# One latent transpose for keys and values, an expert pick in three pieces, and the stack's read-back ahead of the maxima

### Which function is being tuned?

```python
xn = _layernorm(x, axis=-1)
x = x + _L0_attn_ref(xn, Wq, bq, Wk, bk, Wv, bv) + _L0_ffn_ref(xn, ...)
...
def mla_attention(x, Wq, Wdkv, Wuk, Wuv, Wo, ln_g, ln_b):
    q = (x @ Wq.T).reshape(b, t, N_HEADS, HEAD_DIM).transpose(0, 2, 1, 3)
    latent = layernorm(x @ Wdkv.T, ln_g, ln_b)          # 64 values
    k = (latent @ Wuk.T).reshape(...)
    v = (latent @ Wuv.T).reshape(...)
    q, k = apply_rope(q), apply_rope(k)
    scores = jnp.where(causal, einsum('bhqd,bhkd->bhqk', q, k) / sqrt(HEAD_DIM), -inf)
    return einsum('bhqk,bhkd->bhqd', softmax(scores), v)... @ Wo.T
def moe(x, gate_w, gate_b, W1, b1, W2, b2):
    top = jnp.argmax(x @ gate_w.T + gate_b, axis=-1)     # one of 4 experts
    ...
```

### What was edited?

The normalised latent of both halves of a sequence (128 tokens x 64 each) is put side by side and transposed once; ScalarE applies the layer norm's scale and bias in the copy out, and keys and values come from one product for each half, on rows 0 to 63 and 64 to 127 of TensorE. The pooling of landmarks writes 32 rows for each half. The pick of the expert and the place are cut in pieces and put elsewhere in VectorE's step, with the matmul `rank_` moved along; several small products and copies change places. GpSimd scatters both halves late in its step. SyncE issues the first half of the stack ahead of `spread_m(s, 0)`.

```diff
             def stack_qk(b, p, g):
                 if g == 0:
                     sp.wait_ge(qk_saved, SAVES * (b + 1))
-                else:
-                    sp.wait_ge(exp_filled, past(12 * (b - 1)))
+                sp.wait_ge(exp_filled, past(12 * (b - 2) + 6 * (g + 1)))
...
# SyncE, step
                 if there(s + 1):
                     save_qk(s + 1, (r + 1) % 2)
+                if there(s + 1):
+                    stack_qk(s + 1, (r + 1) % 2, 0)
                 if there(s):
                     spread_m(s, r % 2, 0)
                 if there(s + 1):
-                    stack_qk(s + 1, (r + 1) % 2, 0)
                     stack_qk(s + 1, (r + 1) % 2, 1)
...
# GpSimd, step
                 if there(s + 1):
+                    rope_k(s + 1, g_)
                     soft_k(s + 1, g_)
-                    rope_k(s + 1, g_)
...
                 if there(s + 2):
                     yln_pow(s + 2, f)
+                if there(s - 3):
+                    scatter_waits(s - 3, 0)
+                    scatter(s - 3, w, 0)
+                    scatter_waits(s - 3, 1)
+                    scatter(s - 3, w, 1)
+                if there(s + 2):
                     rope_q(s + 2, f)
...
# ScalarE
+            def kv_copy(b, p, i):
+                act.wait_ge(kv_filled, 2 * b + 2)
                 act.wait_ge(krope_ready, past(2 * (b - 1)))
                 act.wait_ge(pv_filled, past(2 * (b - 3)))
+                for t, bank in ((1, m1), (0, m0)):
+                    copy(kraw[p][:, t, :], bank[:, 0:D]).then_inc(k_ready, 1)
+                    copy(head_slots(vals[i][:, t, :, :], 0, HD),
+                         bank[:, D:2 * D].rearrange("p (j i d) -> p j i d", i=2, d=HD)).then_inc(v_ready, 1)
+            def latT_copy(b, p):
+                act.wait_ge(latT_filled, b + 1)
+                act.activation(latT[p][:, :], m0[:, 0:P], ACT.Identity, scale=ln_g[:, 0:1], bias=ln_b[:, 0:1]).then_inc(latT_ready, 1)
...
                 if there(G):
-                    k_copy(G, g_)
-                    v_copy(G, (r + 1) % 4)
+                    kv_copy(G, g_, (r + 1) % 4)
                 early_exp(3)
+                if there(G):
+                    soft_exp(G, g_, 1)
+                early_exp(4)
                 if there(A):
                     evac(A, mT_filled, mT_ready, mT[1][:, :], m1h[0:PARTS * HG * T, 0:P], 2, 1)
-                early_exp(4)
...
+                late_exp(4)
                 if there(M):
                     evac(M, mT_filled, mT_ready, mT[0][:, :], m1h[0:PARTS * HG * T, 0:P], 2, 0)
-                late_exp(4)
...
                 if there(M):
                     exp_chunk(M, 0, 2)
-                if there(F_):
-                    soft_exp(F_, f, 1)
...
# VectorE, step
-                if there(W):
-                    place(W, w)
                 if there(F_):
                     ln_scalars(F_, f)
...
                 reduce(0, 4)
+                if there(W):
+                    pick_rest(W, w)
                 reduce(0, 5)
...
                 reduce(1, 0)
+                if there(W):
+                    place(W, w)
...
+                if there(G):
+                    landmark_out(G, g_, (r + 1) % 4)
                 reduce(1, 1)
...
+                if there(W):
+                    place_rest(W, w)
...
# TensorE
-                for t in range(T):
-                    ins = pe.transpose(m0[:, t * P:(t + 1) * P], lat[p][:, t, :], ident[:, :])
-                ins.then_inc(latT_filled, 1)
+                pe.transpose(m0[:, 0:P], lat[p][:, :, :].rearrange("p t l -> p (t l)"), ident[:, :]).then_inc(latT_filled, 1)
+            def kv_(b, p):
                 pe.wait_ge(latT_ready, b + 1)
                 pe.wait_ge(l0_ready, 2 * b)
+                pe.wait_ge(mT_ready, past(2 * b - 3))
+                for t, bank in ((1, m1), (0, m0)):
+                    rows_ = slice(t * L, (t + 1) * L)
+                    mm(bank[:, 0:2 * D], latT[p][rows_, :], wkv[rows_, :]).then_inc(kv_filled, 1)
...
             def oT_(b, p):
                 pe.wait_ge(o_ready, 2 * b + 2)
-                pe.wait_ge(slot_ready, past(5 * b - 3))
...
             def mT_(b, g):
                 if g == 0:
-                    pe.wait_ge(mid_ready, upto(b + 2, B))
+                    pe.wait_ge(l0_ready, upto(2 * b + 4, 2 * B))
                 elif isinstance(b, int) and b + 2 >= B:
                     pe.wait_ge(l0_ready, 2 * B)
                 else:
-                    pe.wait_ge(v_ready, b + 3)
+                    pe.wait_ge(v_ready, 2 * (b + 2) + 1)
...
-                    mm(m1[:, 0:D], pool4[:, t, :], kh[p][:, t, :], start=(t == 0), stop=(t == T - 1))
+                    landmarks = slice(t * L // T, (t + 1) * L // T)
+                    mm(m1[landmarks, 0:D], pool4[:, t, landmarks], kh[p][:, t, :])
...
                 chunk(0, 0)
                 exps(0, 3)
+                chunk(0, 1)
+                exps(0, 4)
                 if there(A):
                     mT_(A, 1)
-                if there(W):
-                    rank_(W, w)
-                chunk(0, 1)
-                exps(0, 4)
                 vals_(0, 0)
-                if there(G):
-                    eqT_(G, g_)
                 if there(O):
                     oT_(O, o_)
                 chunk(0, 2)
+                if there(G):
+                    eqT_(G, g_)
...
                 if there(G):
                     mid_(G, g_)
+                if there(W):
+                    rank_(W, w)
                 chunk(1, 0)
                 exps(1, 3)
                 if there(F_):
                     projA(F_, f, 0)
-                if there(M):
-                    mT_(M, 0)
+                if there(G):
+                    l0_(G, g_)
                 if there(A):
                     pvT_(A, 0)
                 chunk(1, 1)
                 exps(1, 4)
                 vals_(1, 0)
+                if there(M):
+                    mT_(M, 0)
                 if there(F_):
                     projA(F_, f, 1)
-                if there(G):
-                    l0_(G, g_)
```

More of the change, by code:

```diff
@@ L63, in build @@
         wb = sb("wb", [P, D + L])
-        wkv = sb("wkv", [L + 1, 2 * D])
-        ln_g = sb("ln_g", [L, 1])
-        ln_b = sb("ln_b", [L, L + 1])
+        wkv = sb("wkv", [P, 2 * D])
+        ln_g = sb("ln_g", [P, 1])
+        ln_b = sb("ln_b", [P, 1])
         n1w = sb("n1w", [P, 1])
@@ L104, in build @@
         yln = two("yln", [P, T])
-        lat = two("lat", [P, T, P])
-        latT = two("latT", [L + 1, S])
+        lat = two("lat", [P, T, L])
+        latT = two("latT", [P, P])
         kraw = two("kraw", [P, T, D])
@@ L209, in build @@
         moe_loaded = sem("moe_loaded")
-        bias_ready = sem("bias_ready")
         x_loaded = (sem("x_loaded0"), sem("x_loaded1"), sem("x_loaded2"), sem("x_loaded3"))
@@ L229, in build @@
         latT_ready = sem("latT_ready")
-        k_filled = sem("k_filled")
-        v_filled = sem("v_filled")
+        kv_filled = sem("kv_filled")
         pvs_ready = sem("pvs_ready")
@@ L285, in build @@
         bias_ready_v = sem("bias_ready_v")
-        lnb_filled = sem("lnb_filled")
         gate_filled = sem("gate_filled")
@@ L405, in _ @@
                 sp.dma_start(t[tuple(slice(None) for _ in t.shape)], dram[n]).then_inc(w_loaded, 16)
-            sp.dma_start(wkv[0:L, :], dram["wkv"]).then_inc(w_loaded, 16)
+            sp.dma_start(wkv[:, :], dram["wkv"]).then_inc(w_loaded, 16)
             load_x(1, 1)
@@ L472, in rope_k @@
             def rope_k(b, p):
-                pool.wait_ge(k_ready, b + 1)
+                pool.wait_ge(k_ready, 2 * b + 2)
                 pool.wait_ge(qrope_ready, 2 * b + 2)
@@ L523, in step @@
                 if there(s + 1):
+                    rope_k(s + 1, g_)
                     soft_k(s + 1, g_)
-                    rope_k(s + 1, g_)
-                if there(s - 3):
-                    scatter_waits(s - 3, 0)
                 if there(s + 2):
                     ln_pow(s + 2, f)
-                if there(s - 3):
-                    scatter(s - 3, w, 0)
                 if there(s + 1):
                     parts(s + 1, g_)
-                if there(s - 3):
-                    scatter_waits(s - 3, 1)
                 if there(s - 2):
                     finish(s - 2, o_, (r - 2) % 4)
-                if there(s - 3):
-                    scatter(s - 3, w, 1)
-                if there(s - 2):
                     finish_row(s - 2, o_, (r - 2) % 4)
@@ L601, in copy @@
                 return act.activation(dst, src, ACT.Copy, scale=scale)
-            def k_copy(b, p):
-                act.wait_ge(k_filled, b + 1)
+            def kv_copy(b, p, i):
+                act.wait_ge(kv_filled, 2 * b + 2)
                 act.wait_ge(krope_ready, past(2 * (b - 1)))
-                copy(kraw[p][:, :, :], m0[:, 0:S].rearrange("p (t n) -> p t n", t=T)).then_inc(k_ready, 1)
-            def v_copy(b, i):
-                act.wait_ge(v_filled, b + 1)
```

(79 more changed lines are left out.)

### What did one profiled run look like?

One profiled execution on the slowest core, in us unless ns is written; L12 is line 12 of the kernel. 1 busy time (PEld: TensorE's weight loads), 2 busy tenths in 40 slices (PEclk: granted clock), 3 DMA queues, 4 the chain that ended last, 5 costly groups with the idle time before them and its releaser, 6 DMA issues. The chain is left out here.

```text
span 512.7 us, 14201 instructions
## 1 busy us (share of the span) xinstructions
PE 437.2 (85%) x4597; PEld 330.8 (65%) x4597; DVE 338.2 (66%) x1121; ACT 298.9 (58%) x866; POOL 284.4 (55%) x428
## 2 busy tenths in 40 slices
PE   0576899999999999999999999999988820999993
PEld 0255676776776666776776666776756510999993
DVE  4436778686878778686878778686776332566662
ACT  0243566666766666666766666666645611777871
POOL 4255455646557574846557574846523331477774
PEclk9997999999999999999999999999999965899997
DMA  7615434234251524244252524234251323333330
GB/s 199 128 28 121 110 81 107 74 77 131 50 147 46 128 75 107 77 94 130 52 135 58 129 74 108 80 81 121 50 143 30 105 103 82 96 99 105 106 87 18
DMA packets 42604, 48.31 MB, mean 94 GB/s; under 512 B 8833, under 2 KB 35526, under 8 KB 42028
## 3 DMA queue, kind: packets, MB, share of 16 engines
q1 hardware_dynamic: 36828, 37.71, 29.4%
q0 software_dynamic: 2656, 6.31, 3.5%
q10 hardware_dynamic: 3056, 3.48, 3.1%
HBM read 31.73 MB, written 15.55 MB: 92 GB/s over the span
## 5 line engine op out<-in xcount | busy, mean ns | idle before, releaser
L864 DVE TENSOR_REDUCE nmax<-ps_max 128x2 f32<-128x512 f32 (+1 forms) x192 | 130.3, 686 | 76.6 <-PE ps_max L1128 75.0
L644 ACT ACTIVATE prob<-ps_exp 128x512 f32<-128x512 f32 x192 | 114.9, 600 | 60.3 <-PE ps_exp L1128 59.9
L1128 PE MATMUL ps_max<-kst,qst 128*128 128x128 bf16 (+1 forms) x768 | 76.2, 221 | 6.4 <-DMA kst<-k_parts 5.3
L1128 PE MATMUL ps_exp<-qst,kst 128*128 128x128 bf16 (+1 forms) x768 | 75.1, 219 | 0.2 <-DMA qst<-mT 0.2
L1128 PE MATMUL ps_pv<-prob,vals 128*32 128x128 f32 (+1 forms) x1024 | 67.9, 338 | 0.0
L1128 PEld LDWEIGHTS ps_max<-kst,qst 128*128 128x128 bf16 (+1 forms) x768 | 57.4, 100 | 13.7 <-DMA kst<-k_parts 6.2
L442 POOL TENSOR_TENSOR kh<-eqk,sk 128x256 f32<-128x256 f32 x16 | 9.8, 614 | 87.4 <-DVE sk L854 87.4
L1128 PEld LDWEIGHTS ps_exp<-qst,kst 128*128 128x128 bf16 (+1 forms) x768 | 55.0, 98 | 3.1 <-issue 0.4
L518 POOL DMA_INDIRECT by_expert<-rows,slot_u x32 | 33.7, 1052 | 29.0 <-DVE slot_u L940 24.0
L1128 PE MATMUL ps_max<-mask,ident 128*128 128x150 bf16 (+1 forms) x192 | 48.2, 251 | 0.0
L1128 PE MATMUL ps_exp<-mask,ident 128*128 128x150 bf16 (+1 forms) x192 | 48.2, 251 | 0.0
(11 more groups left out here) (176 smaller groups left out, 1039.8 us busy)
## 6 DMA issues: line engine op xcount, KB each, us to landing
qst<-q_parts SPq DMA_DIRECT2D x96, 96.0 KB
kst<-k_parts SPq DMA_DIRECT2D x96, 96.0 KB
tile_in<-by_expert SPq DMA_DIRECT2D x35, 128.5 KB, 2.1
q_parts<-part SPq DMA_DIRECT2D x16, 192.0 KB
k_parts<-part SPq DMA_DIRECT2D x16, 192.0 KB
x_in<-in_x SPq DMA_DIRECT2D x16, 128.0 KB, 2.3
q_parts<-part SPq DMA_DIRECT2D x16, 128.0 KB
prob<-in_w SPq DMA_DIRECT2D x2, 1024.0 KB, 4.8
```

Source lines behind the costliest of these rows:

```text
L644: act.activation(dst, src, ACT.Exp).then_inc(exp_ready, 1)
L864: dve.tensor_reduce(dst, src, axis=AX.X, op=ALU.max, negate=True).then_inc(max_read, 1)
L1128: return pe.matmul(o_, lhsT, rhs, start=start, stop=stop)
```

### How long did it take before?

| what | before |
|---|---|
| median of 3 runs | 513.82 us (513.73 to 517.06) |
| the profiled execution's own time | 514.44 us |
| span of the profile | 512.7 us |
| busy: TensorE / VectorE / ScalarE / GpSimd | 85% / 66% / 58% / 55% |
| one steady step: from one transpose of the group 1 maxima to the next (200.62 to 223.69 us) | 23.07 us |
| TensorE busy in 110 to 320 us | 200.86 of 210 us |
| seven DMA issues of half a stack on SyncE (215.91 to 218.64 us) | 2.73 us |
| landing of a load of x, median | 2.1 us |

### What was expected?

TensorE bounds today's 23.07 us step; afterwards a loop through SyncE's read-back and spread, summing to 23.4 to 24.8 us. At some 23.65 over 14 or 15 steps it costs 8 us, ends unchanged: 521 us, range 502 to 531.

### Did it help?

Slower: a run takes 5.0% more time than it did.

| what | before | after |
|---|---|---|
| median of 4 runs each | 515.32 us (513.73 to 517.06) | 546.7 us (539.09 to 549.64) |
| ratio, 95% interval | | 1.0496 (1.0414 to 1.0578) |
| the profiled execution's own time | 514.44 us | 539.09 us |
| span of the profile | 512.7 us | 537.3 us |
| mean of ten steps, from the sixth to the sixteenth q transpose | 23.08 us | 23.84 us |

The change made the kernel about 5% slower. Two of the four executions of the changed kernel (549.53 and 549.64 us) count as a slower state and are left out of the ratio, so it is less than the ratio of the medians.

What follows compares the result with a forecast made beforehand.

Steps and rivals of the forecast that it cites:

- slower by over 1%: Whole kernel: the outcome given chance 0.48, against 0.32 for faster by over 1% and 0.2 for within 1%.
- The loop: Steady step: exponent matmul, q transpose, saves, read-back ahead of spread on SyncE, back to exponent matmul; 23.4 to 24.8 us.
- the way to the q transpose: Loop term, from the exponent matmul to the next step's q transpose: 9.29 less 1.1, so 8.2 us.
- the saves landed: Loop term, from the saves' issue end until they land: 2.1 (the x load's median) to 3.55 us.
- the spread took 2.85 us to land: Loop term, landing of the group 0 maxima's spread before the exponent matmul: forecast at about 2.0 us.
- The ends are unchanged: First and last steps: no change in cost; the loop costs 8 us over 14 or 15 steps only.
- The gain: TensorE's steady step: about 1.2 us less from both idles, one latent transpose and some pooling columns, to 21.9 us.
- The two idles: TensorE, before the transposes of the maxima (0.53 us) and of the attention output (0.35 us): the change removes both.
- the product for keys and values: TensorE's step: streams as many columns as before, so no saving was forecast.
- The other way that the prediction named: Saves and spread land sooner with scatters moved away; loop below TensorE's 21.9 us, 15 steps times 1.2 give 496 us.

### Why was the prediction wrong on the size, and right on the way?

The prediction gave 521 us, at most 531, and held slower by over 1% for likeliest, at 0.48; measured were 546.7 us, 1.0496 times before (1.0414 to 1.0578).

**The main cause.** SyncE issues both transfers in one queue, and the change put the read-back of the next sequence's parts (seven issues, 2.71 us) ahead of the spread of the group 0 maxima, and moved the transpose of these maxima behind the landmark output on TensorE. The exponent matmul, which needs the spread, then waited 25.0 us in all for it, against 0.2 before. With the spread alone taken off SyncE's queue and issued by ScalarE the kernel took 520.39 us (1.0114 times before); with order and transpose both put back, and all else still changed, it took 512.65 (0.9934). With only the order put back it took 535.78, with only the transpose 542.02; the changed order alone, put into the kernel before, gave 567.98. So the shared queue is the main cause, and the changed kernel has no free order on it: the read-back ahead delays the spread, and the spread ahead delays the read-back, as long as the maxima come late.

**The loop was right.** The prediction summed a loop from the exponent matmul to the transpose of the next q, its parts, their saves, the read-back, the spread and back to the exponent matmul, 23.4 to 24.8 us and likeliest 23.65. Measured in one step were 7.76 + 7.60 + 1.79 + 2.71 + 0.73 + 2.85 = 23.44 us, and eight of the last thirteen steps take 23.4 to 23.9; the mean of the last ten, with one that has a stretch at half clock, is 23.84. That the sum came out so near is partly luck, for its terms were off in opposite ways: the way to the q transpose took 7.76 us, not 8.2; the saves landed in 1.79 us, not 2.1 to 3.55; and the spread took 2.85 us to land among the stack's reads, not 2.0, a figure for which no row was given.

**"The ends are unchanged" failed.** The prediction charged the loop to 14 or 15 steady steps and held that the first and last steps cost as before. This is the step that broke the sum. The profiled execution is 24.6 us longer. The third q transpose and the sixteenth, before and then after, and two waits for the spread outside the steady part:

```profile
68.16 0.41 PE L1175 MATMUL m<-ident,qrot 128*128 128x128 f32 x2 [0.34 <-POOL krot L442]
...
366.26 0.41 PE L1175 MATMUL m<-ident,qrot 128*128 128x128 f32 x2 [0.57 <-POOL krot L442]
```

```profile
66.00 0.61 PE L1127 MATMUL ps_exp<-qst,kst 128*128 128x128 bf16 x4 [3.66 <-DMA qst<-mT]
...
74.95 0.44 PE L1170 MATMUL m<-ident,qrot 128*128 128x128 f32 x2
...
384.43 0.44 PE L1170 MATMUL m<-ident,qrot 128*128 128x128 f32 x2
...
399.91 0.52 PE L1127 MATMUL ps_exp<-qst,kst 128*128 128x128 bf16 x4 [2.22 <-DMA qst<-mT]
```

The third q transpose is already 6.8 us late, the sixteenth 18.2 us, so the thirteen steps between cost 11.4 us, not far from the 8 forecast for 14 or 15 steps; the end adds another 6.4. Without the 13.2 us of the ends the profiled execution would have stayed within the range. The loop holds there as well: the first spread lands 3.66 us late for its matmul, and towards the end another wait of 2.22 us stands at 399.91 us. VectorE's later update of the running count of places (`taken`) holds TensorE 1.22 and 1.67 us in two of the last steps. With order and transpose put back the third q transpose came at 71.84, 3.7 us late, and the stretch from the sixteenth to the end took 149.1 us, against 152.9 in the changed kernel and 146.4 before: so about half of what the ends cost goes with the order and the transpose. The other half was not isolated. One thing in the traces is that TensorE runs slow for longer at the start (the same product of four passes takes 1.65 us at 36.06, where it took 1.15 at 35.13 before), though the granted clock of 30 to 42 us reads 1.00 in both. The profiled execution is also the fastest of the four, 7.6 us under the median. What the others add to it stands in no trace, and the median less the 13.2 us would still be 533.5, over the range.

**The clock was left out.** The prediction had no term for it. The granted clock was 1.00 of full speed in 110 to 360 us before and 0.98 after. One stretch at the lower level, 1.2 of 2.4 GHz, lies in the step from 216.72 to 241.57 us, which took 24.85 us: TensorE idled 1.32 us for the spread, and right behind that a group of eight value matmuls took 0.66 us, where the same group took 0.43 in the step before.

```profile
232.47 0.40 PE L1127 MATMUL ps_exp<-qst,kst 128*128 128x128 bf16 x4 [1.32 <-DMA qst<-mT]
...
232.90 0.66 PE L1127 MATMUL ps_pv<-prob,vals 128*32 128x128 f32 x8
```

```profile
234.00:236.00 2.00, 2.00 (x23) 1.40 (x22) 0.69 (x1) 1.35 (x4) 0.00 (x0) 0.50 0.40 107
```

Three of the thirteen steps hold such a stretch and took 24.65 to 24.85 us; nine took 23.4 to 24.4. By these rows some 3 of the 11.4 us are the clock's and some 8 the loop's, an estimate. From the sixteenth q transpose to 490 us the clock stood at half for about 34 us in all, against 24 before. Each stretch in the thirteen steps began within 2 us behind a wait for the spread, and no step of the kernel before, nor of the one with order and transpose put back, has one from the third q transpose to the sixteenth; but not every wait brought one, and the longest in these steps, 2.22 us, did not. With the order alone put into the kernel before, where TensorE waited 36.8 us for the spread, the mean over 110 to 360 us was 0.93. The Trainium skill, page "TensorE: Matmul & The Clock Gate", section "HAM oscillation — how this bites in real kernels", describes DMA waits that recur in a loop and return the clock to half speed each time. Here it happened in some of the steps only, and behind waits of 1.3 to 1.6 us, where the page's example has 3 to 5. Executions of the changed kernel ranged over 539.09 to 549.64 us, those of before over 513.73 to 517.06.

**The gain was there, and smaller than written.** The prediction took 1.2 us off TensorE's own step of 23.07, to 21.9. The two idles that it named, 0.53 us before the transpose of the group 1 maxima and 0.35 before that of the attention output, went; and the product for keys and values, which it gave no saving since as many columns stream, fell from 1.10 to 0.70 us on half the rows at a time. With the spread on ScalarE the shortest steps took 22.03 us, close to the 21.9. But with order and transpose both put back the steps stayed at 22.62: new waits for VectorE, 0.49 us for its placing and 0.44 for its maxima in each step, stand where the old idles were, so the kernel gained 0.7% in all. The other way that the prediction named, 496 us with a loop that stays below 21.9 because saves and spread land sooner, was not reached by any run: the saves were read back sooner (1.79 us after their last issue, against 3.55 in one step before), but the loop still took 23.44.

### What carries over to other kernels?

When two transfers share one issuing queue, draw the loop that each order closes, with its issues and landings, and compare it with the step; moving the producer of one of them later on its own engine can leave no good order at all, as it did here. Undo one part of a change, and look whether the wait is gone or has only moved to the other transfer: here, with the order alone put back, it went from 25.0 us on the spread to 20.7 on the read-back. A loop that binds in the steady part can bind in the first and last steps too, as this one did with waits of 3.66 and 2.22 us, so its cost is not just steps times excess.

### What was not expected of the hardware?

A spread of 12 KB needed 2.0 to 3.8 us from the end of its issue to the waiting matmul behind the stack's reads on the same queue (2.85 in the step followed above), and 2.5 to 3.8 us on ScalarE's queue beside them: another queue saved the standing in line, not the landing. Some waits of 1.3 to 1.6 us for a DMA, once in a step, were followed by a stretch at a granted clock of 0.50, and such a step took 24.65 to 24.85 us where most others took 23.4 to 23.9; so a late transfer can cost more than its own wait. With 36.8 us of such waits in the execution, single ones up to 4.6 us, the granted clock had a mean of 0.93 over 250 us; before, with 0.2 us of them, it was 1.00.
